# Output projection of 28 batches: Strassen's seven half products over four of five feature blocks, 54 matmuls a batch in place of 60

**Trace summary.** The page is one execution under the profiler, slowest core; times in us unless marked ns, Lnnn a source line. Parts: engine busy times, 40 slices in busy tenths (PEclk is TensorE's granted clock), DMA queues, the critical chain, the costliest instruction groups (busy, mean ns, idle before and its releaser), DMA issues.

```text
span 2020.8 us, 45650 instructions
## 1 busy us (share of the span) xinstructions
PE 1994.3 (99%) x16568; PEld 1868.5 (92%) x16568; DVE 1185.6 (59%) x3265; ACT 1210.9 (60%) x4093; POOL 669.5 (33%) x1447
## 2 busy tenths in 40 slices
PE   8999999999999999999999999999999999899999
PEld 7899999999999999999999999999999998799999
DVE  7666666666665665666666656666666666533333
ACT  7566666666666666666666666666666666411111
POOL 0333333333333333333333333333333333233322
PEclk9999999999999999999999999999999999999999
DMA  8777777777777777777777777777777777576665
GB/s 314 140 112 119 122 121 121 127 126 122 121 122 123 127 124 121 123 120 126 127 124 122 122 119 126 124 120 122 120 113 111 120 122 145 154 235 225 234 218 184
DMA packets 165423, 283.83 MB, mean 140 GB/s; under 512 B 14016, under 2 KB 117696, under 8 KB 161120
## 3 DMA queue, kind: packets, MB, share of 16 engines
q1 hardware_dynamic: 164928, 280.88, 72.5%
q10 hardware_dynamic: 288, 0.26, 0.0%
HBM read 112.66 MB, written 42.60 MB: 77 GB/s over the span
## 4 chain that ended last, share of the span: by engine, by line
PE 89%; DMA 5%; DVE 2%; ACT 2%; issue 1%; SPq 1%; POOL 0%; ACTq 0%; DVEq 0%; POOLq 0%
PE acc L896 67%; PE pv L984 7%; PE scores L999 7%; PE scoresT L1014 7%; DMA stacked<-qk 4%; ACT scores L638 1%; DMA x_in<-in_x_dram 1%; PE acc L925 0%; SPq L412 0%; DVE neg_max L804 0%; PE scoresT L940 0%; DMA spare<-in_L_xattn_w_k_ip_dram 0%; DVE wv_lo L731 0%; DVE stacked L857 0%; PE pv L925 0%
## 5 line engine op out<-in xcount | busy, mean ns | idle before, releaser
L638 ACT ACTIVATE scores<-scores,neg_max 128x248 f32<-128x248 f32 x1280 | 564.9, 442 | 302.5 <-DVE neg_max L804 299.8
L684 ACT ACTIVATE probsT<-scoresT 128x1024 f32<-128x1024 f32 x320 | 332.2, 1038 | 196.8 <-PE scoresT L1014 196.7
L518 POOL TENSOR_TENSOR shift<-neg_max,logs 128x8 f32<-128x8 f32 x320 | 65.0, 203 | 1059.3 <-ACT logs L651 936.1
L804 DVE TENSOR_REDUCE neg_max<-scores 128x4 f32<-128x992 f32 x320 | 377.7, 1180 | 0.0
L896 PE MATMUL acc<-cT_hi,wk_lo 128*128 128x248 f32 (+1 forms) x1304 | 360.4, 276 | 0.0
L896 PE MATMUL acc<-cT_hi,wk_hi 128*128 128x248 f32 x1280 | 357.0, 279 | 0.0
L896 PE MATMUL acc<-cT_lo,wk_hi 128*128 128x248 f32 x1280 | 353.1, 276 | 0.0
L896 PE MATMUL acc<-wv_hi,cT_hi 128*128 128x320 f32 x1024 | 324.3, 317 | 0.5 <-DVE wv_lo L731 0.4
L896 PE MATMUL acc<-wv_hi,cT_lo 128*128 128x320 f32 x1024 | 316.8, 309 | 0.0
L896 PE MATMUL acc<-wv_lo,cT_hi 128*128 128x320 f32 x1024 | 316.6, 309 | 0.0
L638 ACT ACTIVATION_READ_ACCUMULATOR scores<-scores,neg_max 128x1 f32 x1280 | 264.3, 207 | 0.0
(11 more groups left out here) (128 smaller groups left out, 4110.1 us busy)
## 6 DMA issues: line engine op xcount, KB each, us to landing
stacked<-qk SPq DMA_DIRECT2D x480, 256.0 KB, 6.1
ctx_in<-in_ctx_cols_dram SPq DMA_DIRECT2D x32, 1024.0 KB, 6.7
x_in<-in_x_cols_dram SPq DMA_DIRECT2D x32, 640.0 KB, 9.3
attn_dram<-attnT SPq DMA_DIRECT2D x160, 128.0 KB, 4.5
late<-attn_dram SPq DMA_DIRECT2D x30, 640.0 KB, 7.1
late<-in_x_dram SPq DMA_DIRECT2D x30, 640.0 KB, 5.0
out_dram<-x_in SPq DMA_DIRECT2D x16, 640.0 KB, 6.1
out_dram<-ctx_in SPq DMA_DIRECT2D x15, 640.0 KB, 6.0
```

Source lines behind the costliest of these rows:

```text
L518: nc.gpsimd.tensor_tensor(shift[:, r, :, :], neg_max[:, r, :, :], logs[:, r, :, :], ALU.subtract).then_inc(shift_step, 1)
L638: ins = nc.scalar.activation(scores[:, h, 0:TEXT], scores[:, h, 0:TEXT], ACT.Exp, bias=neg_max[:, r, 0, h:h + 1], accum_out=sums[:, r, 0, ...
L684: nc.scalar.activation(probsT[:, t, :, :], scoresT[:, :, :], ACT.Exp).then_inc(probsT_done, 1)
L804: nc.vector.tensor_reduce(neg_max[:, r, 0, :], scores[:, :, 0:TEXT], AX.X, ALU.max, negate=True).then_inc(max_done, 1)
```

**Starting point.**

- median of 3 runs: 2021.76 us (2020.41 to 2022.73)
- the profiled execution: 2022.69 us, span 2020.8 us
- TensorE matmul busy: 1994.3 us (99%), 16568 instructions
- VectorE busy: 1185.6 us (59%)
- ScalarE busy: 1210.9 us (60%)
- GpSimd busy: 669.5 us (33%)
- DMA traffic: 283.83 MB, mean 140 GB/s

**Reference program.**

```python
q = _split_heads(hidden_states @ w_q, HEADS)
k = _split_heads(text @ w_k, HEADS)
v = _split_heads(text @ w_v, HEADS)
out_text = _merge_heads(_sdpa(q, k, v))
out_ip = _merge_heads(_sdpa(q, ip_h @ w_k_ip, ip_h @ w_v_ip, mask=mask_ip))
out = out_text + IP_SCALE * out_ip       # (32, 256, 640)
out = out @ w_out + b_out                # w_out: (640, 640)
out = out + residual
```

**Change tried.** For batches 4 to 31 the first four of the five feature blocks are taken as a 2 x 2 block matrix (two pairs of feature blocks by two blocks of query rows), as is `w_out` (the pairs by two halves of its columns), and multiplied by Strassen's algorithm in its Winograd form: seven half products of 6 matmuls each, in place of eight. The fifth feature block is added into three of these products where it belongs (3 matmuls each) and has a product of its own for the fourth group: 42 + 12 = 54 matmuls.

GpSimd makes the four mixed weights once, from a second copy of `w_out`, and for each batch three mixed attention blocks (S1, S2, S3) and a fourth in place (four operations of 256 elements a partition). The attention that is split is so 2,048 elements wide, not 1,280. The products go to eight PSUM places (`product_banks`), in place of three; ScalarE copies the first to SBUF and VectorE combines the products in ten additions where there were four. The attention of batch b + 3 is loaded after the split of b + 1. The sweep over these batches is unrolled where it was a loop.

```diff
--- before.py
+++ after.py
@@ -164,15 +164,15 @@
             period(b, b % turns, b > 0, b < B)
 
     DRAINED = 4
...
+    PRODUCTS, READS = 8, 10
+    LAST_READ = (3, 2, 3, 5, 7, 8, 9, 10)
+    RES_READ, ROWS_READ = 6, (8, 10)
+    MIX_T1, MIX_T3, MIX_T2, MIX_T4 = range(4)
+    MIX_S1, MIX_S3, MIX_S2 = range(3)
+
+    def out_sweep(period):
+
+        for b in range(DRAINED, B):
             period(b, b % 2)
 
     def drained(s):
...
 
 
@@ -260,11 +264,42 @@
 
             return isinstance(b, int) and b < 2
 
...
+
+
+        w_mix = wk_hi[:, :, :].rearrange("p n d -> p (n d)").rearrange("p (w i j d) -> p w i j d", w=2, i=4, j=2)
+        x_at, c_at = (1 - X_NEXT) * DB * S, 2 * DB * S + (1 - C_NEXT) * CB * S
+        w_out_again = [w_out_rows[:, at:at + 2 * D].rearrange("p (j d) -> p j d", j=2) for at in (x_at, c_at)]
+
+        BASE, MIXED = CHUNKS * S, (CHUNKS + 3) * S
+        wide = [[t[:, :, :].rearrange("p n d -> p (n d)")[:, at:at + MIXED] for t, at in pair] for pair in (
+            ((wq_hi, 0), (wv_lo, 0)), ((attn_raw, 0), (late_rows, 0)), ((wk_lo, 0), (wk_lo, MIXED)))]
+
+        partial = [kip[:, :, :, :].rearrange("p c j s -> p (c j s)").bitcast(F32)[:, D + n * HALF:D + (n + 1) * HALF]
+                   for n in range(3)]
+
...
...
@@ -288,6 +323,11 @@
         def out_acc(g):
 
             return acc[:, OUT_BANKS[g], 0:HALF]
+
+        def product_banks():
+
+            halves = [t[:, n:n + 2, :].rearrange("p h k -> p (h k)") for t in (scores, scoresT) for n in (0, 2)]
+            return [t[:, 0:HALF] for t in halves + [pv] + [acc[:, n, :] for n in range(RING)]]
 
         def groups_since(g):
 
...
@@ -415,6 +459,9 @@
                         if not cur and s == 0:
                             sp.wait_ge(acc_full, item_number(B, ORDER[0]))
                             load_residual(1, 1)
+                            for k in range(2):
+                                sp.dma_start(w_out_again[k], w_out[2 * k * P:2 * (k + 1) * P, :].rearrange(
+                                    "(j p) d -> p j d", p=P)).then_inc(w_out_again_in, 16)
                             load_attention(2, 0)
                         if not cur and s == 1:
                             load_residual(2, 0)
@@ -438,14 +485,19 @@
 
                 def load_residual(b, odd):
 
-                    if started(b - 3):
+                    if b >= DRAINED + 2:
+                        sp.wait_ge(product_out, READS * (b - 2 - DRAINED) + RES_READ)
+                    elif started(b - 3):
                         sp.wait_ge(out_ready, 4 * (b - 1))
                     sp.dma_start(residual(b, odd), in_groups(x[b])).then_inc(
                         res_early[odd] if is_early(b) else res_loaded[odd], 16)
 
                 def store(b, odd):
 
-                    sp.wait_ge(out_ready, 4 * (b + 1))
+                    if b < DRAINED:
+                        sp.wait_ge(out_ready, 4 * (b + 1))
+                    else:
+                        sp.wait_ge(product_out, READS * (b + 1 - DRAINED))
                     sp.dma_start(in_groups(out[b]), out_sb[odd]).then_inc(out_saved[odd], 16)
 
                 sweep(sp, period, apart=1, turns=TURNS)
@@ -458,13 +510,14 @@
                     if not last(b):
                         load_residual(b + 1, 1 - odd)
                     store(b - 1, 1 - odd)
-                    if not (isinstance(b, int) and b + 2 >= B):
-                        load_attention(b + 2, odd)
-
-                out_sweep(sp, out_period)
+                    if b + 3 < B:
+                        load_attention(b + 3, 1 - odd)
+
+                load_attention(DRAINED + 2, DRAINED % 2)
+                out_sweep(out_period)
                 odd = (B - 1) % 2
                 for t in range(QB):
-                    sp.wait_ge(out_ready, 4 * (B - 1) + 2 * (t + 1))
+                    sp.wait_ge(product_out, READS * (B - 1 - DRAINED) + ROWS_READ[t])
                     sp.dma_start(in_groups(out[B - 1])[:, 2 * t:2 * t + 2, :], out_sb[odd][:, 2 * t:2 * t + 2, :]) \
                         .then_inc(out_saved[odd], 16)
                 sp.wait_ge(out_saved[1 - odd], 16 * (B // 2))
@@ -532,6 +585,20 @@
                             pool.wait_ge(bias_in, 16)
                         if not cur and s in (0, 1, 3, 5, 7):
                             with_bias((s + 1) // 2, (s + 1) // 2 % 2)
+                        if not cur and s == 2:
+                            pool.wait_ge(w_out_again_in, 32)
+                            for to, k in ((MIX_T1, 0), (MIX_T3, 1)):
+                                nc.gpsimd.tensor_tensor(w_mix_raw[:, 1, to, :, :], w_out_again_at(k, 1),
+                                                        w_out_again_at(0, k), ALU.subtract).then_inc(w_mixed, 1)
+                        if not cur and s == 4:
+                            pool.wait_ge(w_mixed, 2)
+                            nc.gpsimd.tensor_tensor(w_mix_raw[:, 1, MIX_T2, :, :], w_out_again_at(1, 1),
+                                                    w_mix_raw[:, 1, MIX_T1, :, :], ALU.subtract).then_inc(w_mixed, 1)
+                            pool.wait_ge(w_mixed, 3)
+                            nc.gpsimd.tensor_tensor(w_mix_raw[:, 1, MIX_T4, :, :], w_out_again_at(1, 0),
+                                                    w_mix_raw[:, 1, MIX_T2, :, :], ALU.subtract).then_inc(w_mixed, 1)
+                        if not cur and s == 6:
+                            mixed(DRAINED, DRAINED % 2)
 
                 def with_bias(b, odd):
 
@@ -544,13 +611,30 @@
                                             .to_broadcast([P, QB, 2, HALF]), ALU.add) \
                         .then_inc(res_ready, 1)
 
+                def mixed(b, odd):
+
+                    m = 4 * (b - DRAINED)
+                    a11, a12, a21, a22 = (wide_block(RAW, odd, k, t) for t in range(QB) for k in range(2))
+                    s1, s3, s2 = (wide_mix(RAW, odd, i) for i in (MIX_S1, MIX_S3, MIX_S2))
+                    pool.wait_ge(attn_loaded[odd], 8 * (b - odd))
+                    nc.gpsimd.tensor_tensor(s1, a21, a22, ALU.add).then_inc(attn_mixed, 1)
+                    nc.gpsimd.tensor_tensor(s3, a11, a21, ALU.subtract).then_inc(attn_mixed, 1)
+                    pool.wait_ge(attn_mixed, m + 1)
+                    nc.gpsimd.tensor_tensor(s2, s1, a11, ALU.subtract).then_inc(attn_mixed, 1)
+                    pool.wait_ge(attn_mixed, m + 3)
+                    nc.gpsimd.tensor_tensor(a21, a12, s2, ALU.subtract).then_inc(attn_mixed, 1)
+
                 sweep(pool, period, apart=1, turns=TURNS)
                 
                 def out_period(b, odd):
+                    if b + 2 < B:
+                        mixed(b + 2, odd)
                     if not last(b):
                         with_bias(b + 1, 1 - odd)
 
-                out_sweep(pool, out_period)
+                mixed(DRAINED + 1, 1 - DRAINED % 2)
+
+                out_sweep(out_period)
 
             def hi_of(turn, item):
 
@@ -625,8 +709,13 @@
                         transposed = chunk_at(b, turn, s, PROBS_LAG, prev, cur)
                         if transposed:
                             probabilities(transposed, 0)
-                        if not cur and s in (2, 4, 6):
-                            attn_leading(s // 2 + 1, (s // 2 + 1) % 2)
+                        if not cur and s in (2, 4, 7):
+                            attn_leading((s + 2) // 2, (s + 2) // 2 % 2)
+                        if not cur and s in (4, 6):
+                            n = s // 2 - 2
+                            act.wait_ge(w_mixed, 2 * (n + 1))
+                            nc.scalar.activation(w_mix[:, 0, 2 * n:2 * (n + 1), :, :],
+                                                 w_mix_raw[:, 1, 2 * n:2 * (n + 1), :, :], ACT.Copy).then_inc(w_mix_hi, 1)
                         got = unit_at(b, turn, s, SCORES_LAG, prev, cur)
                         if got:
                             ub, _, u = got
@@ -688,17 +777,25 @@
                         act.wait_ge(attn_early[odd], 16)
                     else:
                         act.wait_ge(attn_loaded[odd], 8 * (b - odd))
-                    if started(b - 3):
+                    if b >= DRAINED:
+                        act.wait_ge(attn_mixed, 4 * (b + 1 - DRAINED))
+                    if b >= DRAINED + 2:
+                        act.wait_ge(product_full, PRODUCTS * (b - 1 - DRAINED))
+                    elif started(b - 3):
                         act.wait_ge(out_full, 4 * (b - 1))
-                    nc.scalar.activation(attn(HI, b, odd), attn(RAW, b, odd), ACT.Copy).then_inc(attn_hi_done, 1)
+                    nc.scalar.activation(split_part(HI, b, odd), split_part(RAW, b, odd), ACT.Copy).then_inc(attn_hi_done, 1)
 
                 sweep(act, period, apart=1, turns=TURNS)
 
                 def out_period(b, odd):
+                    act.wait_ge(product_full, PRODUCTS * (b - DRAINED) + 1)
+                    if b >= DRAINED + 2:
```

(132 more changed lines are left out.)

**Effect.** Run time went up by 2.5%.

The kernel became slower: 2072.88 us, median of four runs (2066.87 to 2074.60), against 2022.15 us for the kernel before, also a median of four runs; the ratio is 1.0247, with a 95% interval of 1.0225 to 1.0269. The spans differ by 2072.8 - 2020.8 = 52.0 us.

A forecast was written before the change was run, and what follows sets the result against it. The prediction took TensorE's output matmuls to set the pace, with VectorE close behind. From 2021.8 us it took 24.7 for fewer matmuls and added 4 for VectorE, 1 for the ring and 3 for drain and end: 2005.1 us, range 1998 to 2015.

The forecast's parts named there:

- TensorE's gain: Sweep over 28 batches: 54 output matmuls in place of 60 take 7.93 us a batch, not 8.81, giving back 24.7 us.
- VectorE's own load: Sweep: ten additions and a wider split take 7.9 us a batch, about 8.1 with self-waits, just above TensorE's 7.93; charged 4 us.
- The step that failed: Sweep: VectorE's and GpSimd's measured durations priced the new work; GpSimd's 2,970 ns bias add plus 2.7 us mixing fits the period.
- The ring: Sweep: split, load, mixing, bias add, three additions, next split take 14.5 (16.5) us over two batches; mostly hidden, charged 1 us.
- The drain and the start of the sweep: Last attention's drain and sweep's end: preparing mixed weights plus a deeper VectorE backlog costs 3 us; no start charge.
- The way to the other side: Sweep batches stretched to about 8.9 us and GpSimd's shift operations stalled 6 us in the drain: 2030 us; chance of slower 0.06.

**Why the prediction was wrong.**

The time was forecast at 2005 us and measured at 2072.88 us.

**The main cause.** In the sweep over 28 batches VectorE set the pace at 10.52 us a batch, since its operations with two SBUF inputs and GpSimd's operations that read SBUF stop each other for the rest of an instruction. The stops add 78.5 us to VectorE over the sweep, 2.8 us a batch on top of 7.4 us of work (an undisturbed batch takes 5.2 us for the additions and 2.2 us for the split); of the remaining 0.3 us a batch most is time in which it waited for another engine, 3.4 us of 150. With memsets in place of GpSimd's mixing and bias add, so that it was as busy but only wrote, the kernel took 2005.14 us; with three of VectorE's additions taking one operand from PSUM (their partial sums left out) and GpSimd untouched, 2006.62 us in one run. Each removes the stops from another side, the first wholly, the second up to 8.6 us in the split, and they give back 67.7 and 66.3 us.

The Trainium skill has this rule on the page "SBUF — State Buffer", section "Who interferes with whom": a VectorE instruction with two SBUF inputs contends with a GpSimd instruction that reads SBUF, and not with one that only writes it. The traces agree: 320-element additions with two SBUF inputs took up to 3,258 ns and those with one PSUM input 494 ns at most, and beside GpSimd's memsets, from batch 6 on, none of VectorE's operations was stretched.

**TensorE's gain: right.** It was put at 6 matmuls x 146.8 ns x 28 = 24.7 us, with 7.93 us for a batch of 54. With GpSimd's operations cut to one element a row, and again with memsets in their place, the batches came every 7.92 us.

**VectorE's own load: right in kind, charged too high.** It was put at 7.9 us, 8.1 us with self-waits (waits for its own last result), and charged with 4 us. It is 7.4 us with the self-waits, below TensorE's 7.92 us: the recorded durations of a batch add up to 7.8 us, but an operation can start about 0.08 us before the record of the one ahead ends. So by itself it costs nothing in the steady state: with GpSimd only writing, TensorE was busy for 150.00 of 150 us and VectorE for 139.63 us.

**The step that failed: the durations were carried over as if each engine worked alone.** The 1,493 ns of the split and the 2,970 ns of the bias add were read from a stretch in which they hardly met: VectorE had 58.37 us of work in 150 us and GpSimd 50.50 us, and the split stood in a gap while the bias add began 4 us later. The change filled VectorE, made four operations a batch with two SBUF inputs out of one (the split, now of 2,048 elements, and three additions that combine a partial product with the residual, one of them right behind the split), and doubled GpSimd's reading from 2.97 to about 5.85 us. So they meet: 57 of VectorE's operations in the 28 batches were over 0.2 us above the minimum of their kind, two a batch. In the forecast these stops were put at nothing; they measured 2.8 us a batch. The prediction checked whether GpSimd fits into the period, which it does, and not whom it stops.

The trace before had the sign, in the drain of the attention. There the split that takes 1,493 ns took 3.78 us, with a bias add under way, shown in the timelines of VectorE and of GpSimd (two bias adds in one row) before:

```profile
1746.03 3.78 DVE L874 TENSOR_TENSOR wv_lo<-late,wv_lo 128x1280 fp32r<-128x1280 f32 x1 [0.27 <-ACT wv_lo L693]
1745.52 7.06 POOL L543 TENSOR_TENSOR late<-late,kip 128x1280 f32<-128x1280 f32 x2
```

and the maximum of the bias add stood at 4,157 ns beside a median of 2,970 ns. The group means that the forecast used, from 1800 to 1950 us, hold neither.

**The ring: forecast as mostly hidden, and so it was where the stops were gone.** The ring is the circle over two batches from a split through the next load into the same buffer, the mixing, the bias add and three additions to the next split. The loads took 3.8 to 4.3 us, not the 5.0 to 7.0 us from the bursts of the kernel before. With the ring's GpSimd part kept at 5.63 us by memsets, which read nothing, a batch took 7.92 us. In the changed kernel the ring does appear on the chain of waits, because the stops lengthen two of its members. Its own share is small all the same: VectorE, which takes each step of the ring's splits and additions, waited for other engines for 3.4 of 150 us.

**The drain and the start of the sweep: mis-sized.** Preparing the weights in the drain and a backlog at the end were charged with 3 us. In the changed kernel the last value product of the drain started at 1765.56 us, against 1763.02 us before, 2.5 us later: GpSimd's last two weight mixings and a bias add were running while VectorE's four CASTs into `stacked` took 6.61 us together, where they had taken 3.69 us. These CASTs have a single SBUF input, `turned`, and took 0.285 to 0.291 us where GpSimd was idle; beside a bias add one took 2.73 us before and 2.85 us after. So operations with two SBUF inputs are not the only ones that are stopped. The start was not seen at all. In the run with memsets batches 4 and 5 still had GpSimd's real work, and took 10.42 and 10.13 us where the later ones took 7.92 us, 4.7 us too much. The sweep there began 1.9 us later than before (first matmul at 1772.5 us, against 2017.32 - 28 x 8.81 = 1770.6 us). Together these are 6.6 us; the stretch behind the last addition was 0.3 us shorter than before, and the rest, 6.3 us, is what that kernel's span, 2002.4 us, lacks of the full gain (2020.8 - 24.7 = 1996.1 us). That the undisturbed kernel came out at the forecast 2005 us is thus partly chance: a charge of 4 us for VectorE's load, which cost nothing, stood where the start should have been.

**The granted clock is a consequence.** From 1800 to 1950 us it was 0.94 of full speed in the changed kernel, a mean between TensorE's two levels of 1.2 and 2.4 GHz, with TensorE busy for 122.45 us and waiting in the gaps; it was 1.00, the upper level throughout, in the run with memsets, in which TensorE had no gap. After a stretch in which TensorE was busy for 1.33 of 5 us (1866 to 1871 us), the clock was 0.50 of full speed and 15 matmuls took 4.37 us; 11 us later, at 1.00, 15 took 2.20 us. No run separates what this cost in all, but VectorE, which had the products to wait for, waited for TensorE for 2.0 of 150 us.

**The way to the other side** was foreseen in kind and not in cause: a slower kernel, 2030 us, by a batch of 8.9 us and a drain stalled for 6 us. The batch was priced by self-waits and the ring, where the stops made it 10.52 us, and the drain lost 2.5 us.

**What to carry to other kernels.**

Before work is moved to VectorE and GpSimd side by side, list which VectorE operations read two SBUF tiles (and which cast from SBUF to SBUF) and which GpSimd operations read SBUF, and price each meeting at up to the whole length of the other instruction: a 0.48 us addition became 3.25 us behind a 2.92 us bias add. With one input straight from PSUM such an addition cost the same 0.48 us and was never stopped, 494 ns at most. Look at minimum and maximum of one shape, not at the mean: a stop is counted as busy time and is in no list of waits. And set the stops against the time that the stopped engine has free: the first 0.57 us a batch cost nothing here.

**What the runs showed of the hardware.**

- The two engines take turns: in the run without the mixing GpSimd's bias add, stopped for about 1.7 us by a split, ran as soon as the split ended, and then the next VectorE operation with two SBUF inputs stood for 2.78 us, though it is recorded from 1854.59 us on, back to back with the split. VectorE operations that ran back to back did not keep GpSimd out.
- One long GpSimd operation cost far more than short ones of the same sum: cutting one of 2.92 us gave 57.7 us back, cutting four of 0.73 us gave 9.1 us (2072.88 - 2015.19 and 2072.88 - 2063.77, one run for each cut). The stops left in VectorE were 28.7 and 75.0 us. Less the 16 us that VectorE has free over 28 batches, an estimate, these are 13 and 59 us; the two kernels took 10.1 and 58.6 us more than the one with memsets. The same estimate for the whole changed kernel is 78.5 - 16 = 62.5 us, and it took 67.7 us more.
- GpSimd wrote 3,072 elements a row in 2,668 ns and 768 in 741 ns, while its addition of 1,280 elements took 2,970 ns.
